# A fused attention-and-expert block on eight cores: matmul order in the expert steps, early products, and a second home for weight blocks

## The edit

Five things change. In the expert steps the inverse transform moves up behind the forward one, and the two first-layer and the two second-layer calls of a step stand together. The `s2c` matmuls are issued two at a time. The first forward transform of a half (with its multiply on VectorE) is issued ahead of the product before the last of x2. In the stage without experts the first two products with W_out are issued within the convolution's last steps, and the later loop skips them. The weight blocks of the sums 1 and 3 get a second home, so that two sets of blocks can be loaded at a time; the sums of y wait until the fourth set has been stored.

```diff
 
         if n >= 6:
             return [utile(t) for t in range(NTQ)]
+        if n in (1, 3):
+            return [blk(s_abc, i) for i in range(3)] + [blk(s_r2, 4)]
         return [blk(s_hb, i) for i in range(3)] + [s_g]
 
     def staging(m):
@@ -339,7 +341,7 @@
 
         kind, g, sub = SUMMED[n]
         for m, (i, j) in enumerate(((0, 0), (0, 1), (1, 0), (1, 1))):
-            eng.dma_start(as_chunk(home(n)[m]), quarter(kind, g, i, j, sub)).then_inc(*dma("tw_in", n, m))
+            eng.dma_start(as_chunk(home(n)[m]), quarter(kind, g, i, j, sub)).then_inc(*dma("tw_in%d" % (n in (1, 3)), n, m))
 
     def sums_out(eng, n):
 
@@ -835,9 +837,10 @@
                         pe.wait_ge(*at("s2cw", f))
                         pe.wait_ge(*every("setup2"))
                     if n >= 3:
-                        while ready < len(SPIKES) and SPIKE_SLOT[ready] + 2 <= n:
+                        while ready + 1 < len(SPIKES) and SPIKE_SLOT[ready + 1] + 2 <= n:
                             s2c(f, *SPIKES[ready])
-                            ready += 1
+                            s2c(f, *SPIKES[ready + 1])
+                            ready += 2
                     for what, t in after_slot(n):
                         if a < NQ and what in ("turn0", "turn1"):
                             turn_xn(a, t, int(what[4]))
@@ -872,6 +875,11 @@
                         for u in range(4, 8):
                             forward(0, 1, u)
                             inverse(0, 1, u - 2)
+                            if u == 5:
+                                pe.wait_ge(*at("gate", 0, 0, 5))
+                                product("out", 0, 0, 1, 0, at("ev", "x2", 0, 1, "C22"))
+                            if u == 7:
+                                product("out", 0, 1, 1, 1)
                         inverse(0, 1, 6)
                         inverse(0, 1, 7)
                 elif a < NQ:
@@ -889,6 +897,11 @@
                             waits = (at("xnS", a, {6: "S2", 5: "S1", 7: "S3", 3: "S4"}.get(pr, "S1")),)
                         if n == 0 and h == 0:
                             pe.wait_ge(*at("xn_at", a, 3, 7))
+                        if n == 19:
+                            pe.wait_ge(*at("ev", "x1", a, h, "C12"))
+                            if h == 0:
+                                pe.wait_ge(*at("gates_ev", f))
+                            forward(a, h, 0)
                         product(kind, a, h, pr, g % 2, *waits)
                         if h == 0 and n == 0:
                             for q in tail:
@@ -911,17 +924,15 @@
 
                 if f >= 0 and a < NQ:
                     pe.wait_ge(*at("ev", "x2", a, h, "C12"))
-                    if h == 0:
-                        pe.wait_ge(*at("gates_ev", f))
                     for u in range(8):
-                        forward(a, h, u)
+                        if u:
+                            forward(a, h, u)
+                        if u >= 2:
+                            inverse(a, h, u - 2)
                         first_layer(f, 16 * h + 2 * u)
+                        first_layer(f, 16 * h + 2 * u + 1)
                         if u:
                             second_layer(f, 16 * h + 2 * u - 2)
-                        if u >= 2:
-                            inverse(a, h, u - 2)
-                        first_layer(f, 16 * h + 2 * u + 1)
-                        if u:
                             second_layer(f, 16 * h + 2 * u - 1)
                     second_layer(f, 16 * h + 14)
                     second_layer(f, 16 * h + 15)
@@ -941,15 +952,14 @@
             if a < NQ:
                 for n, (g, pr) in enumerate(side_by_side()):
                     waits = ()
+                    if a == 0 and n < 2:
+                        continue
                     if n == 0:
-                        if f >= 0:
-                            waits = (at("relu", f, 31), at("mul", a, 1, 7))
-                        else:
-                            waits = (at("mul", 0, 1, 7), at("ev", "x2", 0, 1, "C22"))
+                        waits = (at("relu", f, 31), at("mul", a, 1, 7))
                     elif g == 0 and pr in (6, 5, 7, 3):
                         waits = (at("yS", a, {6: "S2", 5: "S1", 7: "S3", 3: "S4"}[pr]),)
                     elif g == 0 and pr == 2:
-                        waits = (at("gate", a, 1, 5),)
+                        waits = (at("gate", a, 1, 5), at("mul", a, 1, 7))
                     elif g == 0 and pr == 4:
                         waits = (at("gate", a, 1, 7),)
                     if g == 0 and pr == 1:
@@ -1268,6 +1278,8 @@
                             dv.wait_ge(*(at("yout%d" % t, f - 1) if f else every("tw_out%d" % QUADS[SUMMED[6 + t]])))
                         dv.wait_ge(*at("w", a, 0, 4))
                     for n, (g, pr) in enumerate(in_turn(3)):
+                        if n == 19:
+                            mul(a, h, 0)
                         for step in STEPS[pr]:
                             evict(PROJ[g], a, h, step)
                         if h == 1 and n in (0, 1):
@@ -1287,7 +1299,8 @@
 
                 if f >= 0 and a < NQ:
                     for u in range(8):
-                        mul(a, h, u)
+                        if u:
+                            mul(a, h, u)
                         if u >= 2:
                             gate(a, h, u - 2)
                         if u == 4:
@@ -1300,6 +1313,8 @@
                 if f >= 0:
                     gate(a, 1, 6)
                     gate(a, 1, 7)
+                if a == 0:
+                    dv.wait_ge(*every("tw_out%d" % QUADS[SUMMED[3]]))
                 sums(s_r2, 1024, "yS", a, ("S1", "S3"), FIVE)
                 dv.wait_ge(*at("mm", "out", a, 1, 1, 0))
                 sums(s_r2, 1024, "yS", a, ("S2",), FIVE)
@@ -1536,9 +1551,12 @@
                 if a == 0:
                     for i in range(3):
                         n = 3 * h + i
-                        if n:
+                        if n == 0:
+                            blocks_in(ac, 0)
+                            blocks_in(ac, 1)
+                        elif n != 4:
                             ac.wait_ge(*every("tw_out%d" % QUADS[SUMMED[n - 1]]))
-                        blocks_in(ac, n)
+                            blocks_in(ac, 5 if n == 5 else n + 1)
                         if n < 5:
                             sums_out(ac, n)
                         ac.wait_ge(*at("tw", PROJ[i], h))
@@ -1593,7 +1611,7 @@
         def sum_part(n, m):
             b11, b12, b21, b22 = home(n)
             if m == 0:
-                gp.wait_ge(*at("tw_in", n, 3))
+                gp.wait_ge(*at("tw_in%d" % (n in (1, 3)), n, 3))
                 gp.tensor_tensor(b11, b12, b11, Alu.subtract)
             if m == 1:
                 gp.tensor_tensor(b12, b22, b12, Alu.subtract)
```

## The computation

```python
def attn(x):                       # called on layernorm(x)
    xn = layernorm(x) * gamma + beta
    v, x1, x2 = split(xn @ W_in + b_in)          # 1024 -> 3 x 1024
    y = fft_conv(v, k0) * x1                     # per channel, 128 taps
    y = fft_conv(y, k1) * x2
    return x + (y @ W_out + b_out)
def ffn(x):                        # called on layernorm(x)
    flat = sigmoid(x @ enc_W + enc_b)            # 1024 -> 2048
    cont = flat @ s2c_W + s2c_b                  # 2048 -> 64
    logits = tanh(cont @ rW1 + rb1) @ rW2 + rb2  # 8 experts
    gates = top-2 of softmax(logits), normalised
    h = relu(einsum('nm,emh->enh', cont, We1) + be1)      # 64 -> 1024 per expert
    out = einsum('enm,ne->nm', einsum('enh,ehm->enm', h, We2) + be2, gates)
    spikes = sigmoid(out @ c2s_W + c2s_b)        # 64 -> 2048
    return layernorm(sigmoid(spikes @ dec_W + dec_b)) * ln_g + ln_b
x = x + layernorm(attn(layernorm(x)))
x = x + layernorm(ffn(layernorm(x)))
```

## Baseline

| what | value |
| --- | --- |
| time, median of 3 runs | 2430.99 us (lowest 2429.27) |
| the profiled execution's own time | 2447.58 us |
| span of the profiled core | 2446.0 us (8 cores: 2396.5 to 2446.0) |
| TensorE busy | 2305.0 us (94%) |
| VectorE, ScalarE, GpSimd busy | 30%, 20%, 29% |
| chain that ended last: PE, DMA, POOL, DVE | 77%, 7%, 3%, 3% |
| mean granted TensorE clock, core 3 and cores 4 to 7 | 0.952 and 0.970 to 0.977 |

### Its profile

How to read it: one execution, slowest core, us unless ns; L and a number is a source line. 1 busy time by engine, 2 the same in 40 slices (tenths; PEclk the granted TensorE clock), 3 DMA queues, 4 the chain that set the end, 5 groups by cost and what they waited for, 6 DMA issues and landing times.

```text
span 2446.0 us, 28102 instructions; the slowest of 8 cores (2396.5 to 2446.0 us)
## 1 busy us (share of the span) xinstructions
PE 2305.0 (94%) x9928; PEld 1688.0 (69%) x9928; DVE 736.7 (30%) x1246; ACT 493.0 (20%) x778; POOL 700.0 (29%) x570
## 2 busy tenths in 40 slices
PE   6989886999999999999999999999999999999994
PEld 5867575878384788878475578877657378875384
DVE  2334434112423441232323541122232433121004
ACT  1000003320302220340201230241120321034501
POOL 3236633220604340230412521121240704031032
PEclk9988887999999999999999999989999999999997
DMA  7766755874253456555344355553524346454342
GB/s 163 223 199 191 222 155 181 267 232 138 78 172 113 149 169 191 163 157 154 86 133 135 109 193 172 165 162 122 146 78 142 110 152 191 158 148 97 100 147 56
DMA packets 242279, 374.11 MB, mean 153 GB/s; under 512 B 53552, under 2 KB 182336, under 8 KB 242144
## 3 DMA queue, kind: packets, MB, share of 16 engines
q1 hardware_dynamic: 212800, 309.96, 42.3%
q10 hardware_dynamic: 24720, 47.59, 6.1%
q0 software_dynamic: 4624, 14.77, 3.4%
HBM read 315.58 MB, written 56.69 MB: 152 GB/s over the span
## 4 chain that ended last, share of the span: by engine, by line
PE 77%; DMA 7%; POOLq 3%; POOL 3%; DVE 3%; issue 2%; ACTq 2%; ACT 1%; DVEq 1%; SPq 0%
PE pb L585 35%; PE pb L580 19%; PE pb L770 5%; PE pb L754 5%; DMA s_g<-L_ffn_enc_W 3%; PE pb L722 2%; DMA tw<-s_hb 2%; PE pb L723 2%; PE pb L790 1%; PE pb L677 1%; PE pb L735 1%; PE pb L739 1%; PE pb L741 1%; POOLq L1612 1%; PE pb L736 1%
## 5 line engine op out<-in xcount | busy, mean ns | idle before, releaser
L585 PE MATMUL pb<-s_ring,s_m 128*128 128x256 f32 x3072 | 687.4, 385 | 3.8 <-DMA s_ring<-L_attn_W_in 3.6
L585 PEld LDWEIGHTS pb<-s_ring,s_m 128*128 128x128 f32 x3072 | 590.5, 193 | 95.5 <-issue 14.0
L580 PE MATMUL pb<-s_r,s_ring 128*128 128x256 f32 x1792 | 418.6, 393 | 7.4 <-ACT s_abc L1414 3.7
L580 PEld LDWEIGHTS pb<-s_r,s_ring 128*128 128x128 f32 x1792 | 346.6, 196 | 70.7 <-issue 23.1
L1440 ACT ACTIVATE s_hb<-pb,s_be 128x512 f32<-128x512 f32 x256 | 161.4, 686 | 662.3 <-PE pb L754 654.6
L1611 POOL TENSOR_TENSOR s_st<-s_st,s_half 128x1 f32<-128x1 f32 (+1 forms) x80 | 60.2, 752 | 754.0 <-DVE s_st L1060 754.0
L1621 POOL TENSOR_TENSOR s_cv<-s_cv 128x512 f32<-128x512 f32 x64 | 83.1, 1298 | 589.2 <-DVE s_cv L1115 589.2
L585 PE MATMUL pb<-s_ring,s_r 128*128 128x256 f32 x896 | 214.3, 399 | 0.0
L585 PEld LDWEIGHTS pb<-s_ring,s_r 128*128 128x128 f32 x896 | 176.0, 199 | 46.9 <-issue 22.1
L580 PE MATMUL pb<-s_m,s_ring 128*128 128x256 f32 x672 | 153.1, 388 | 6.3 <-DVE s_abc L1011 6.3
L1392 ACT ACTIVATE s_u<-s_u,s_st 128x1024 f32<-128x1024 f32 x65 | 79.4, 1239 | 393.8 <-issue 255.1
(11 more groups left out here) (159 smaller groups left out, 2254.1 us busy)
## 6 DMA issues: line engine op xcount, KB each, us to landing
s_ring<-tw SPq DMA_DIRECT2D x232, 512.0 KB, 3.5
s_ring<-L_attn_W_in SPq DMA_DIRECT2D x78, 512.0 KB, 6.4
s_ring<-L_ffn_enc_W SPq DMA_DIRECT2D x48, 512.0 KB, 4.3
s_ring<-L_ffn_dec_W SPq DMA_DIRECT2D x48, 512.0 KB, 3.8
s_ring<-L_ffn_We SPq DMA_DIRECT2D x32, 512.0 KB, 4.0
s_cv<-x SPq DMA_DIRECT2D x28, 512.0 KB, 8.4
s_ring<-L_attn_W_out SPq DMA_DIRECT2D x24, 512.0 KB, 7.2
s_u<-x SPq DMA_DIRECT2D x20, 512.0 KB, 4.5
```

The source lines that it names most:

```text
L580: mm = pe.matmul(bank[:, c * 256:(c + 1) * 256], w[:, kc * 256 + c * 128:kc * 256 + c * 128 + 128], a[:, ka * 256:(ka + 1) * 256], start=f ...
L585: mm = pe.matmul(bank[:, c * 256:(c + 1) * 256], a[:, ka * 256 + c * 128:ka * 256 + c * 128 + 128], w[:, kc * 256:(kc + 1) * 256], start=f ...
```

## Expected

TensorE, busy 94% of the span and leading the chain of waits with 77%, was taken as the bound. Terms of 22, 9, 11 and 17 us sum to 59, or 2372; a few microseconds returned: 2376 us, 2350 to 2402.

## Measured

Faster: a run takes 3.1% less time than it did.

| kernel | runs compared, us | all runs, us |
| --- | --- | --- |
| before | 2411.61, 2429.27, 2430.99 and, beside the experiments, 2413.78, 2416.51, 2430.28, 2432.79, 2433.93 | up to 2805.82 |
| after | 2347.92, 2351.98 | median 2390.0, up to 2488.39 |

The changed kernel takes 0.9689 of the time before, 95% interval 0.9623 to 0.9756: it is 3.1% faster, about 75 us. The median of 2390.0 us also holds two runs in which one die was held at a lower clock; the ratio leaves them out. The prediction was 2376 us, 2.3% faster.

A forecast was written before the change was run, and what follows sets the result against it.

The forecast's parts named there:

- the one of the start: First quarter's start: earlier weight-block loads save 12 us, W_out products in the convolution's idle time 7 less 2; together 17 us.
- Changes of tile shape in the expert steps: Expert steps: three changes between whole-array and half-array matmuls left of six; 0.55 us saved per full step, 22 us in all.
- The price of 0.18 us a change: Expert step of 7.96 us: eight groups make 6.9, the other 1.1 us belong to six changes, about 0.18 each.
- The pairs of `s2c` calls in the encoder passes: Four encoder passes: the same price per change on some eight pairs in each pass gives 9 us.
- The early forward transform: Each half: fills the kept-bank wait, 6.3 us in six, and removes 5 of the second transform's 8.0 us; together 11 us.
- The second home for weight blocks: Start: TensorE waits 15.6 us for GpSimd's combine behind loading blocks; two homes load a round earlier, counted 12 us.
- the price of the start: Start: of three TensorE waits for GpSimd's combine, 15.6 us in all, 12 us were counted as saved.
- The two early W_out products: Lone convolution: two of fourteen to sixteen products move into its idle time: 7 us, less 2 for transforms they delay.
- work moved into idle time shortens the stage behind it: Stage behind the lone convolution: two W_out products done in idle time save 7 us, less 2 for delayed transforms.
- A denser TensorE lowering the clock: Long product stretch already at clock 0.90: a few microseconds return; about 2445 us if loads also stall; slower: chance 0.02.

## Afterwards

### Why the prediction was right in direction and size, and where it was wrong

The forecast was 2376 us, a gain of 59 us less a few. The kernel gained about 75 us (0.9689 of before, interval 0.9623 to 0.9756), 67 us on a core whose stages can be compared one by one. Two terms were close, one was a fifth too small, and the one of the start was wrong in both of its parts. That these two errors have opposite signs brought the sum nearer than its terms were.

- **The main cause** is two things of about equal size: TensorE spends less time on changes of tile shape, and in the first quarter it waits less for GpSimd, which waits less for weight blocks. A third is the forward transform that is issued earlier. With the second home for the blocks taken back, the lone convolution, the part of the first quarter that has no expert work beside it, ended at 315.0 us instead of 287.6 and the core's span was 2359.7 instead of 2329.3 us. With the two expert layers alternating again, a half of expert steps took 2.4 us more, 14.4 us in six.
- **Changes of tile shape in the expert steps: counted 22 us, measured 22.** The price of 0.18 us a change had been read from a step of the kernel before. With the early transform put back, so that of the changes to a half of expert steps only the new order of its calls remained, a half took 58.0 us against 61.6 before: 3.6 us, or 21.6 in six halves. Steps with six, five and three changes took 7.96, 7.76 and 7.42 us: 0.20 us for the first change taken out and 0.17 for each of the next two. The Trainium skill, TensorEngine Tiling (Array Packing), Tiling Modes, says that changing the tiling mode drains TensorE; the trace agrees in that each of these changes lost 0.17 to 0.20 us in which TensorE waited for no other engine.
- **The pairs of `s2c` calls in the encoder passes: counted 9 us, measured 7.4**, as the sum of the four passes on one core (114.1 to 112.2 and 112.0 in the two passes in which nothing else differs). The count and the price did not give the nine: eight pairs in four passes at two changes of 0.18 us a pair are 11.5 us. The trace shows seven pairs newly joined in a pass, and 2.0 us for their fourteen changes, 0.14 each. The first pass won under 0.4 us on this core, with waits of 4.2 us for the ring's loads where it had 0.7. This part was not undone by itself.
- **The early forward transform: counted 11 us, measured 13.8** by putting it back. Of this, 6.3 us are the waits for a bank that VectorE still had to read and 4.9 us the waits of a half's second transform, just as they had been read. The wait of 1.2 us behind x2 stayed, in front of the first layer instead of the transform. Of the remaining 2.6 us, 0.4 in a half, 0.1 are this wait, which became shorter (1.10 us for 1.21), and 0.2 the transform, which took 1.71 us where it had taken 1.88 with a change of tile shape right behind it; the rest was not traced.
- **The second home for weight blocks: counted 12 us, measured 27 to 35** at the end of the lone convolution on the eight cores, with the home taken back (31 in the mean). The step that failed is the price of the start: it took only the 15.6 us of the inverse transform's waits for GpSimd, in one of its two forms (512 columns; the other has 128), and left out three things. The other form waits too (6.6 us with the home undone); the forward transform waits for a multiply that waits for GpSimd's combine (9.0 us with the home undone); and the granted clock was lower where TensorE stopped more. Without the home, waits of 32.8 us stood between 129 and 315 us and the mean granted clock there was 0.93; with it, 11.0 us and 0.98, and the same matmuls took 7.2 us less. In the kernel before, on core 3, two equal pairs of matmuls of the inverse transform show what a stop was followed by: 1.02 us without one ahead, 2.05 behind a wait of 8.41:

```profile
161.74 1.02 PE L735 MATMUL pb<-s_cv,s_cons 128*128 128x512 f32 x2
...
181.70 2.05 PE L735 MATMUL pb<-s_cv,s_cons 128*128 128x512 f32 x2 [8.41 <-POOL s_cv L1636]
```

The chain of waits before had shown the size of it: between 160 and 290 us it ran over loads (`s_g<-L_ffn_enc_W`) and stores (`tw<-s_hb`) of blocks and GpSimd's work between them, not over TensorE (core 3; start us, us):

```profile
160.00 11.60 DMA s_g<-L_ffn_enc_W
...
188.20 10.06 DMA tw<-s_hb
...
201.57 18.03 DMA s_g<-L_ffn_enc_W
```

- **The two early W_out products: counted 5 us net, measured none.** With them put back behind the lone convolution, the last W_out product ended 0.5 to 3.9 us earlier on the eight cores. The step that failed is that work moved into idle time shortens the stage behind it. The start of that stage was bounded by VectorE: three sums of y, which cannot start before the last gate, and the evictions behind them, by which VectorE reads the products' results. TensorE reached them two products earlier and waited 5.3 us. In the kernel before, the four products ahead of that point had just covered it.
- **A denser TensorE lowering the clock: a few microseconds allowed for; open.** In the first quarter the clock rose. But in the first encoder pass cores 0 and 1 of the changed kernel took 131 and 133 us at a granted clock of about 0.81, the other six 111 to 114; these two have spans of 2343.0 and 2346.4 us, the six 2324.4 to 2332.2. So this stretch sets the time of the slowest core, and costs it some 18 us. The trace of the kernel before has 114 to 123 us in that pass and no core like these two, but only one execution of it was traced, and with the home undone, and its waits back, two cores passed at 131 and 133 us as well. Whether the denser stream is the cause is not shown.

### What to carry to other kernels

In a stream of matmuls without waits, count the changes of tile shape and group by shape: the price, read here from one step by taking off the groups' own time, held within about a tenth in the steps with fewer changes, and came out about a fifth lower at the short `s2c` matmuls. Work is worth moving into idle time only if the stage that it leaves is bounded by that engine; look at what the next eviction waits for, not at the engine's busy time. Where an in-order engine serves two chains, as GpSimd does the weight sums and the combine, follow the chain of waits through it, since the waits of the last engine show only a part of what a late transfer costs.

### What the runs showed of the hardware

VectorE's three sums of 128x1024 took 10.42 us in the first quarter of the changed kernel and 9.37 with the two early W_out products put back behind the convolution, while GpSimd ran four additions of 128x1024 (9.35 us). In the last of the kernel before's four passes through the attention part, where GpSimd was not at work beside them, the same three took 3.86 us:

```profile
1923.97 3.86 DVE L1174 TENSOR_TENSOR s_r<-s_r 128x1024 f32<-128x1024 f32 x3
```

The slower sums show as longer work and not as a wait, and they set when the first W_out banks are evicted. The Trainium skill, SBUF — State Buffer, in its section on the two separate sides, says that a VectorE operation with two SBUF inputs and a GpSimd operation that reads SBUF exclude each other on a shared port pair for a whole instruction; the trace agrees: together the seven instructions ended 13.1 us after the first began (298.9 - 285.8), about what they take one after the other (3.86 and 9.35). In both traces, and in that of the kernel before with its 8.99 us on core 5, the sums end 3.7 us after GpSimd's last addition.
